# Twelve expert units instead of nine beside the edge batches of a graph kernel, with up and down products interleaved

## What was changed

Twelve units run beside the 18 batches instead of nine. The products of these units form one list of 156, in which the downs of a unit alternate with the ups of the next; the list is spread evenly over 13 places in each of the 18 batches. ScalarE's `gelu` and VectorE's `y_sum` follow the same list. The thirteenth unit runs around the gates, and seven follow. The stores of the finished units are bound to the batch in which a unit ends, and two pieces of the next stage's preparation on VectorE (`x_stats`, `score_weights`) move closer to the end of the shorter list of direct tiles.

```diff
-        LOOP, EARLY = 9, 10
+        LOOP, EARLY = 12, 13
+
+        ORDER, PLACES = "uduuduuduudud", 13
+        PRODUCTS = 13 * LOOP
+
+        def product_at(i):
+
+            if i < 8:
+                return "u", 0, i
+            u, r = divmod(i - 8, 13)
+            if u == LOOP - 1:
+                return "d", u, r
+            return ORDER[r], u + (ORDER[r] == "u"), ORDER[:r].count(ORDER[r])
+
+        def place_of(i):
+            return divmod(i * FFN.batches * PLACES // PRODUCTS, PLACES)
+
+        def products(n, places):
+            return [product_at(i) for i in range(PRODUCTS) if place_of(i)[0] == n and place_of(i)[1] in places]
+
+        def batch_of(u):
+            return place_of(8 + 13 * u + (12 if u < LOOP - 1 else 4))[0]
...
                     one(n)
-                    if n >= NB + 2 and (n - NB) % 2 == 0:
-                        y_store((n - NB) // 2 - 1)
-                for u in range((es.batches - NB - 1) // 2, LOOP):
-                    y_store(u)
+                    for u in range(LOOP):
+                        if batch_of(u) == n - NB - 1:
+                            y_store(u)
+                for u in range(LOOP):
+                    if batch_of(u) >= es.batches - NB - 1:
+                        y_store(u)
...
                 def y_of(n, k):
 
-                    if g == 2 and n % 2:
-                        y_sum(n // 2, k)
+                    if g == 2:
+                        for kind, u, i in products(n, ((0, 1), (2, 3), (4, 5, 6), (7, 8), (9, 10, 11, 12))[k]):
+                            if kind == "d":
+                                y_sum(u, i)
...
-                if n == last - 8:
+                if n == last - 4:
                     x_stats(*range(T // TB - 1))
-                if n == last - 4:
+                if n == last - 2:
                     score_weights(3, *GATS[3])
...
                 def gelu_of(n, *ms):
 
-                    if g == 2 and n % 2 == 0:
+                    if g == 2:
                         for m in ms:
-                            gelu(n // 2, m)
+                            for kind, u, i in products(n, ((0, 1), (2, 3), (4,), (5, 6), (7, 8), (9,), (10, 11), (12,))[m]):
+                                if kind == "u":
+                                    gelu(u, i)
...
                 scale(es.batches - 1, (es.batches - 1) % NB, range(es.last))
+                gelu_of(es.batches - 1, *range(8))
...
-                def expert(n, ups=(), downs=()):
+                def expert(n, place):
 
                     if g == 2:
-                        for k in downs if n % 2 else ():
-                            down(n // 2, k)
-                        for m in ups if n % 2 == 0 else ():
-                            up(n // 2, m)
+                        for kind, u, m in products(n, (place,)):
+                            if kind == "u":
+                                up(u, m)
+                            else:
+                                down(u, m)
 
                 def period(q, j, count, more):
 
                     n = q * NB + j
                     q1, j1 = later(q, j, 1)
-                    expert(n, ups=(0,))
+                    expert(n, 0)
                     if more:
                         targets(q1, j1)
-                    expert(n, downs=(0,))
+                    expert(n, 1)
                     step(n, j, 0)
                     step(n, j, 1)
-                    expert(n, ups=(1,))
+                    expert(n, 2)
                     if more:
                         s_turn(n + 1)
-                    expert(n, downs=(1,))
+                    expert(n, 3)
                     if more:
                         row_ends(n + 1)
-                    expert(n, ups=(2,))
+                    expert(n, 4)
                     step(n, j, 2)
                     step(n, j, 3)
-                    expert(n, ups=(3,), downs=(2,))
+                    expert(n, 5)
+                    expert(n, 6)
                     if more:
                         carry_cols(n + 1)
                         turns(q1, j1, 0)
-                    expert(n, ups=(4,))
+                    expert(n, 7)
                     if more:
                         max_turn(n + 1)
-                    expert(n, downs=(3,))
+                    expert(n, 8)
                     for k in range(4, min(count, 6)):
                         step(n, j, k)
-                    expert(n, ups=(5,))
+                    expert(n, 9)
                     for k in range(6, count):
                         step(n, j, k)
-                    expert(n, ups=(6,), downs=(4,))
+                    expert(n, 10)
+                    expert(n, 11)
                     if more:
                         turns(q1, j1, 1)
-                    expert(n, ups=(7,))
+                    expert(n, 12)
                     if more:
                         ratio_cols(n + 1)
```

## The program it belongs to

```python
h = (x_flat @ W_gat).reshape(M, HEADS, NUM_EXPERTS)
e = leaky_relu(a_src[src] + a_dst[dst])
alpha = softmax of e over the edges of each dst
agg = segment_sum(h[src] * alpha) + b_gat
scores = layernorm(agg).mean over heads
topk_s, topk_i = top_k(scores, 2); w = softmax(topk_s)
for ei in range(4):
    g = where(topk_i == ei, w, 0.0).sum(-1)
    hh = gelu(x @ W1[ei] + b1[ei])              # 256 -> 512
    out = out + g[..., None] * (hh @ W2[ei] + b2[ei])   # 512 -> 256
```

## Where the time went without the edit

| | |
|---|---|
| time, median of 3 | 3257.55 us (3256.27 to 3258.9) |
| the profiled execution | 3261.78 us, span 3260.0 us |
| TensorE busy | 2241.1 us, 69% |
| VectorE busy | 1933.9 us, 59% |
| ScalarE busy | 948.9 us, 29% |
| GpSimd busy | 1627.2 us, 50% |
| the chain that ended last | PE 39%, DVE 23%, POOL 13%, issue 12% |

### Profiler output for the unedited kernel

One profiled execution on the slowest core, in us unless ns is written; L12 is line 12 of the kernel. 1 busy time (PEld: TensorE's weight loads), 2 busy tenths in 40 slices (PEclk: granted clock), 3 DMA queues, 4 the chain that ended last, 5 costly groups with the idle time before them and its releaser, 6 DMA issues.

```text
span 3260.0 us, 43277 instructions
## 1 busy us (share of the span) xinstructions
PE 2241.1 (69%) x11313; PEld 1661.5 (51%) x11314; DVE 1933.9 (59%) x5138; ACT 948.9 (29%) x2484; POOL 1627.2 (50%) x1674
## 2 busy tenths in 40 slices
PE   3776267777765677777558888899777777773443
PEld 1365245555553455555446766677655555552333
DVE  6645577777773445555734444545877777768533
ACT  0330121122223555555524434422411222210122
POOL 0003377777715777777147677000467777730033
PEclk8887587887877888888758889999888788876567
DMA  3211344444414444444032121120444444420245
GB/s 108 87 44 56 77 131 130 127 133 130 129 31 136 133 132 132 133 131 132 22 94 52 38 50 46 42 75 1 124 116 132 130 129 132 129 67 0 53 136 163
DMA packets 162511, 313.13 MB, mean 96 GB/s; under 512 B 36758, under 2 KB 104009, under 8 KB 162147
## 3 DMA queue, kind: packets, MB, share of 16 engines
q0 software_dynamic: 75360, 188.47, 21.5%
q1 hardware_dynamic: 87044, 123.35, 12.3%
HBM read 272.71 MB, written 38.99 MB: 96 GB/s over the span
## 4 chain that ended last, share of the span: by engine, by line
PE 39%; DVE 23%; POOL 13%; issue 12%; DMA 5%; ACT 4%; DVEq 2%; SPq 1%; POOLq 0%; ACTq 0%
PE PS L2146 15%; POOL arena L697 12%; PE PS L2053 5%; PE PS L2065 4%; DVE arena L1093 4%; DMA arena<-tab,idx 3%; PE PS L1956 3%; PE PS L2022 3%; DVE arena L1114 2%; DVE MA L749 1%; PE PS L2043 1%; DVE MX L749 1%; DVE MB L749 1%; PE PS L2250 1%; SPq L444 1%
## 5 line engine op out<-in xcount | busy, mean ns | idle before, releaser
L697 POOL DMA_INDIRECT arena<-tab,idx x1608 | 1564.8, 973 | 1323.4 <-issue 774.2
L2146 PE MATMUL PS<-arena,oneh 128*128 128x272 f32 (+1 forms) x3216 | 990.3, 465 | 173.3 <-DVE arena L1093 82.9
L2146 PEld LDWEIGHTS PS<-arena,oneh 128*128 128x128 f32 x3216 | 701.5, 240 | 407.7 <-DVE arena L1093 122.9
L1114 DVE TENSOR_TENSOR arena<-arena,PS 128x272 f32 (+1 forms) x804 | 315.5, 392 | 219.3 <-PE PS L2146 111.1
L1093 DVE TENSOR_TENSOR arena<-arena,PS 128x512 f32<-128x512 f32 (+1 forms) x584 | 296.5, 560 | 33.2 <-DVE MX L749 4.2
L1628 ACT ACTIVATE oneh<-PS 128x1024 f32<-128x1024 bf16 x204 | 209.0, 1024 | 323.7 <-PE PS L2089 323.7
L749 DVE TENSOR_TENSOR_SCAN MA<-flN,sS 128x128 f32<-128x128 bf16 x102 | 43.5, 426 | 356.5 <-ACT sS L1628 356.5
L2053 PE MATMUL PS<-arena 128*128 128x320 f32 x640 | 221.3, 481 | 14.6 <-ACT arena L1645 14.6
L1956 PE MATMUL PS<-ident,arena 128*128 128x128 f32 (+2 forms) x447 | 83.9, 340 | 206.4 <-DVEq L746 62.7
L2065 PE MATMUL PS<-arena 128*128 128x256 f32 x800 | 190.7, 382 | 0.9 <-DVE arena L1202 0.6
L1709 ACT ACTIVATE arena<-arena 128x256 f32<-128x256 f32 x440 | 185.8, 495 | 0.0
(11 more groups left out here) (356 smaller groups left out, 3032.6 us busy)
## 6 DMA issues: line engine op xcount, KB each, us to landing
onehT<-rel_rows_m SPq DMA_DIRECT2D x84, 512.0 KB, 4.0
arena<-tab,idx POOLq DMA_INDIRECT x1608
tab<-arena SPq DMA_DIRECT2D x15, 660.0 KB, 3.4
onehT<-rel_rows_f SPq DMA_DIRECT2D x18, 512.0 KB, 4.3
xs<-arena SPq DMA_DIRECT2D x1, 7168.0 KB, 38.6
arena<-xs SPq DMA_DIRECT2D x14, 512.0 KB, 4.1
ys<-arena SPq DMA_DIRECT2D x14, 512.0 KB, 3.0
y_units<-arena SPq DMA_DIRECT2D x10, 640.0 KB, 5.6
```

Source lines behind the costliest of these rows:

```text
L697: pool.indirect_dma_start(out=R[:, j, u, 0:c + 8], out_offset=None, in_=tab[g], in_offset=bass.IndirectOffsetOnAxis(ap=idx[:, j, u:u + 1], ...
L1114: tt(a, a, b, ALU.add).then_inc(S("step_done"), 1)
L2146: ins = mm(to, oneh[:, u // G, u % G, :], R[:, j, u, 0:c + 16], start=(u % 2 == 0), stop=(u % 2 == 1))
```

## A guess before measuring

The prediction took GpSimd's gathers to set the pace in the third attention stage and TensorE alone to bound after the gates. From 3257.5 us: 51 off, 14 back in the batches, 3 back for VectorE, giving 3223 us, range 3202 to 3250.

## Timing with the edit

Run time went down by 1.2%.

The changed kernel takes 3219.82 us (3217.97 to 3224.96), the kernel before 3256.91 us beside it: a ratio of 0.988, 95% interval 0.986 to 0.990. The profiled execution has a span of 3223.1 us, 36.9 us less than before.

The account below looks back on a forecast made before the run.

Parts of the forecast that it names:

- The stretch behind the gates: After the gates TensorE alone bounds; three units of 17.1 us each leave this last stretch, worth 51 us.
- 3 us back for VectorE: In the shorter last stretch, thirteen gated additions and the statistics stand closer together on VectorE, adding an estimated 3 us.
- The price in the batches: 216 added instructions, 24 or 5.7 us per pair of batches, mostly fit the gather wait; 1.5 us per pair remain, 14 us.
- the room in the batches: In the third attention stage each pair of batches has one gather wait of 5 to 8 us that added products can fill.
- GpSimd set the pace alone: In the third attention stage GpSimd's gathers set the pace: floor 20.0 us per batch, 40 us for two; pairs took 43.3.
- Which batch waits: In each pair, only the batch full of ups outlasts GpSimd; the batch of downs then waits for the gather.
- The even mix as the source of the room: Mixing ups and downs evenly removes the long and short batches, so 5.7 us per pair fills most of the gather wait.
- The other side, 3311 us: Every added product costs the slow price in the batches' chain: 104 us against 51 saved, 3311 us; chance of slower 0.09.

## Looking back

### Why the prediction was right, and which step of it was wrong

The forecast was 3223 us; the kernel takes 3219.8 us, 0.988 of the time before. The main cause of the gain: three expert units of about 17 us each left the stretch behind the gates, where TensorE hardly pauses (busy for 161.5 of 164.6 us) and sets the time. That stretch fell from 164.6 to 117.3 us. With the old number of units and only the new order of the products the kernel took 0.999 of the time before. The batches that took the units in did not grow, 350.9 to 349.5 us for the first 16; only the last two paid, 37.6 to 47.9 us.

**The stretch behind the gates: right.** Forecast were 51 us off and 3 us back for VectorE. TensorE's busy time there fell by 51.0 us (161.45 to 110.47) and the stretch by 47.3; of the 3.7 us between, 3.6 are TensorE's waits for VectorE's weighted sums, 6.7 us instead of 3.1.

**The price in the batches: the sum near, its place and its reason wrong.** Forecast were 14 us, 1.5 in each pair of batches, because the chain waits for a gather in each pair and the work would mostly fit into that wait. Measured were -1.4 us in 16 batches, +10.3 in the last two and +1.7 around the gates, 10.6 in all. That 14 came so near is luck, as none of it was paid in pairs of batches. In the last two batches hardly a gather is left to hide behind, five downs more stand there, and TensorE's busy time grew by just what the stretch did (30.64 to 40.94 us). With the products kept out of the last batch these two fell to 35.4 us, but the earlier batches grew by 14.1 us for eight products more: they had no room left.

**The step that failed is the room in the batches.** The prediction put the added work into the chain's waits for gathers and counted nothing else. In the 16 batches TensorE waited 27.9 us for gathers before and 5.1 after, and its whole idle time fell by 21.9 us (55.8 to 33.9), while 24 ups and ten downs came in, worth about 43 us. The other part is the granted clock, 0.86 before and 0.95 after. Behind each of eight gather waits of the old kernel it fell from 1.00 to 0.50. Busy time times clock gives 254 and 300 us of work at full speed, 46 us apart, near the 43 from the counts; at 0.86 the 300 us would have taken 349 busy us instead of 316. So the clock is worth about 33 us here, an estimate from these rows. Nor did GpSimd set the pace alone, as the prediction had it: between 1740 and 2040 us it waited 20.3 us in the old kernel for indices that ScalarE writes behind the slow work. That the clock by itself moves this stage is shown, not only argued: five throwaway products put ahead of the gather wait in each batch of ups of the old kernel raised the clock from 0.86 to 0.97, and the 16 batches fell from 350.9 to 329.9 us although 27.7 us of work were added, and GpSimd's wait for indices fell to 1.8 us; that kernel took 0.993 (0.991 to 0.995) of the old one's time. Conversely, in the changed kernel with half the columns of the twelve units' products left out the clock fell to 0.71 and the 16 batches stayed at 350.3 us, and with all but 16 columns left out it fell to 0.50 and they took 385.2 us (one execution each).

The Trainium skill says, in "TensorE: Matmul & The Clock Gate", section "HAM oscillation — how this bites in real kernels", that a matmul loop whose wait for a DMA in every round is long enough for the clock to fall starts every round at the low clock. The trace agrees: behind each of the eight gather waits of the kernel before the granted clock was 0.50; behind one of them an up took 2.25 to 2.43 us, against 1.27 us in the changed kernel's chain.

**Which batch waits: misread.** The prediction put the gather wait into the batch of downs. The marks per batch show 17.3 to 17.6 us for downs and 23.5 to 31.6 for ups; the wait, and the slow work behind it, stand in the batch of ups.

**The even mix as the source of the room: half right.** The new order with nine units gave nothing, 0.999 (0.998 to 1.000): 11.2 us less in 16 batches, 9.5 more in the last two. The clock in the 16 batches stayed at 0.87 there; with twelve units it was 0.95 in the new order and 0.94 in another, so it rose with the moved work and not with the order. But with twelve units the alternation counts: with eight ups and five downs of a unit standing together the 16 batches took 399.3 us and the kernel 3270.2, slower than before, as each product waited for the one bank of its kind to be emptied (42.8 us of such waits against 5.5).

**The other side, 3311 us.** The prediction's other case priced every moved up at 2.43 us and every down at 3.06 (eight records of 0.382). The first price was the half clock's; with the clock up, an up behind a wait takes 1.27 us in the changed kernel's chain, and 1.08 behind the gates. The second adds up records that overlap: a down takes 1.73 us in the chain behind the gates.

Left open: how waits and clock would divide the room at another number of units was not tried; the 33 us rest on the mean clock of the stretch. That the throwaway products would help the changed kernel too was not tried either.

### What to carry to other kernels

Work moved from a stretch that one engine bounds alone is worth its full time there; what it costs in the other stretch is read from that stretch's idle time and, for TensorE, from its granted clock as well. Where the granted clock is below 1.00 and TensorE waits for a transfer, a few throwaway products ahead of the wait are a cheap test of what the clock costs, and may be a gain by themselves (here 23 us of 3261). When products share a bank, try alternating kinds with different banks (here 50 us in 16 batches). Look at the last rounds of a loop as well: what was added behind the last transfers was paid in full here (10.3 us).

### What the hardware showed that was not expected

With all but 16 columns of the moved products left out, TensorE was granted 0.50 of its clock for 385 us on end while the profile called it busy for 356 of them; a busy row alone does not say that the engine is at speed. One load of a down's weights took 332 ns there against 198 ns in the changed kernel, at 0.95. And more work made a stage shorter: 27.7 us of throwaway products took 21 us off 16 batches.
